# A state-space scan on Trainium2: rows of B and C by DMA, half of u on TensorE, a shorter delta stage and norm

## The diff under test

The rows of B and C are computed for four chunks in one bank (32 partitions each), stored to DRAM, and loaded back by DMA spread over all partitions, four states at a time in two buffers (C 1 MB, the left half of B 0.5 MB for each group). A chunk's 512 columns are split in a left and a right half of 256. VectorE forms u's first 192 left columns (dx read from PSUM), GpSimd the other 64; TensorE forms the right half as a product of the turned dx with a diagonal of B, which ScalarE makes from the identity. VectorE scans left and right in two operations; each reads one operand from PSUM. dx is formed by GpSimd a chunk ahead. In the delta stage the bfloat16 parts go, wd1's output is computed twice side by side so that wd2's two products use different 64 rows, and VectorE clamps a chunk ahead. In the first norm one VectorE operation gives the normalised rows, and ScalarE instead of GpSimd adds the residual.

```diff
+                    ve.tensor_scalar(more[:, h], rstd[:, h], 1.0, None, ALU.add)
+                    ve.scalar_tensor_tensor(less[:, h], mean[:, h], -1.0, rstd[:, h], ALU.mult, ALU.mult).then_inc(scales, 1)
...
+                        scale = rr if rms else rstd
                         for j in range(TPC):
                             t = c * TPC + j
-                            ins = ve.tensor_scalar((xc[:, k] if rms else rows(c))[:, j, :], g.X[:, t, :], mean[:, t:t + 1], rstd[:, t:t + 1],
+                            ins = ve.tensor_scalar(rows(c)[:, j, :], g.X[:, t, :], mean[:, t:t + 1], scale[:, t:t + 1],
                                                    ALU.subtract, ALU.mult)
-                        if not rms:
-                            ins.then_inc(rows_ready, 1)
-                        else:
-                            ins.then_inc(centred, 1)
-                            ve.wait_ge(centred, c + 1)
-                            over = rr[:, c * TPC:(c + 1) * TPC].rearrange("p (a o) -> p a o", o=1).broadcast_to([P, TPC, D])
-                            ve.tensor_tensor(rows(c), xc[:, k], over, ALU.mult).then_inc(rows_ready, 1)
+                        ins.then_inc(rows_ready, 1)
...
-                    pool.tensor_tensor(rr[:, h], b[:, h], g.neghalf[:, h], ALU.pow).then_inc(rr_ready, 1)
-                def add_residual(part):
-                    for c in range(part * PT // TPC, (part + 1) * PT // TPC):
-                        tiles = slice(c * TPC, (c + 1) * TPC)
-                        pool.wait_ge(centred, c + 1)
-                        pool.tensor_tensor(g.X[:, tiles, :], g.X[:, tiles, :], xc[:, c % R], ALU.add).then_inc(kept, 1)
-                steps = (root, root_of_square, add_residual) if rms else (root,)
+                    pool.tensor_tensor(b[:, h], b[:, h], g.neghalf[:, h], ALU.pow).then_inc(rooted, 1)
+                    pool.wait_ge(rooted, part + 1)
+                    pool.tensor_tensor(rr[:, h], b[:, h], rstd[:, h], ALU.mult).then_inc(rr_ready, 1)
+                steps = (root, root_of_square) if rms else (root,)
...
+                    if rms:
+                        if c % (PT // TPC) == 0:
+                            act.wait_ge(scales, c // (PT // TPC) + 1)
+                        for t in range(c * TPC, (c + 1) * TPC):
+                            act.activation(g.X[:, t, :], g.X[:, t, :], ACT.Identity, scale=more[:, t:t + 1], bias=less[:, t:t + 1])
...
+        dx = sb("dx", [P, 2, H, CH])
+        cb = sb("cb", [P, 2, GS, CH])
+        bb = sb("bb", [P, 2, GS, LEFT])
+        bT = sb("bT", [P, NC * RIGHT * NS])
...
+        def load_b(sp, k):
+            sp.dma_start(bb[:, k % 2], g.b_dram[k // GS, k % GS].rearrange("(o n) t -> o n t", o=1).broadcast_to([P, GS, LEFT])).then_inc(b_in[k % 2], 16)
+        def load_c(sp, k):
+            at = k // GS * 2 * NS + NS + k % GS * GS
+            sp.dma_start(cb[:, k % 2], g.c_dram[at:at + GS, :].rearrange("(o n) t -> o n t", o=1).broadcast_to([P, GS, CH])).then_inc(c_in[k % 2], 16)
...
+                    for q in range(2):
+                        sp.wait_ge(bcopied, q + 1)
+                        sp.dma_start(g.c_dram[q * P:(q + 1) * P, :], bcs[:, q, :]).then_inc(bstored[q], 16)
+                        for k in range(QC):
+                            sp.dma_start(g.b_dram[q * QC + k].rearrange("a n t -> (a n) t"), bcs[2 * NS * k:2 * NS * k + NS, q, 0:LEFT]).then_inc(bstored[q], 16)
+                        sp.wait_ge(bstored[q], 16 * (QC + 1))
+                        if q == 0:
+                            for k in range(2):
+                                load_b(sp, k)
+                                load_c(sp, k)
...
                         for h in range(H):
-                            ins = pe.matmul(bank_1[r][0:DD, :], g.w("wd1T")[:, h * DD:(h + 1) * DD], xs[:, h, bass.ts(c, CH)],
+                            ins = pe.matmul(bank_1[r], g.w("wd1T")[:, h * P:(h + 1) * P], xs[:, h, bass.ts(c, CH)],
                                             start=(h == 0), stop=(h == H - 1))
                         ins.then_inc(d1, 1)
+                    def rows_bc(q):
+                        for h in range(H):
+                            for k in range(QC):
+                                rows = slice(2 * NS * k, 2 * NS * (k + 1))
+                                ins = pe.matmul(bank_bc[q][rows, :], g.w("wbcT")[:, h * P + 2 * NS * k:h * P + 2 * NS * (k + 1)],
+                                                xs[:, h, (q * QC + k) * CH:(q * QC + k + 1) * CH],
+                                                start=(h == 0), stop=(h == H - 1), skip_group_check=True)
+                        ins.then_inc(bc, 1)
+                    def turn_b(q):
+                        pe.wait_ge(bcopied, q + 1)
+                        for j in range(RIGHT):
+                            ins = pe.transpose(bank_bc[q][:, j * P:(j + 1) * P], bcs[:, q, LEFT + j * P:LEFT + (j + 1) * P], g.ident)
+                        ins.then_inc(bturned, 1)
                     def step(c, r, last):
                         pe.wait_ge(d1c, c + 3)
                         pe.wait_ge(dl, c + 1)
                         for h in range(H):
-                            ins = pe.matmul(bank_2[r][h], g.w("wd2T")[0:DD, h * P:(h + 1) * P], t1[:, r, :], start=True, stop=True)
+                            rows = slice(h * DD, (h + 1) * DD)
+                            ins = pe.matmul(bank_2[r][h], g.w("wd2T")[rows, :], t1[rows, r, :], start=True, stop=True)
                         ins.then_inc(d2, 1)
                         if not last:
                             narrow(c + 1, 1 - r)
-                        pe.wait_ge(rest, c + 1)
-                        for h in range(H):
-                            ins = pe.matmul(bank_bc[r], g.w("wbcT")[:, h * P:(h + 1) * P], xs[:, h, bass.ts(c, CH)],
-                                            start=(h == 0), stop=(h == H - 1))
-                        ins.then_inc(bc, 1)
...
+                    rows_bc(0)
+                    for r in range(2):
+                        step(r, r, False)
+                    rows_bc(1)
+                    for q in range(2):
+                        turn_b(q)
...
+                    def take_bc(q):
+                        act.wait_ge(bc, q + 1)
+                        act.activation(bcs[:, q, :], bank_bc[q], ACT.Copy).then_inc(bcopied, 1)
+                    def take_bT(q):
+                        act.wait_ge(bturned, q + 1)
+                        for j in range(RIGHT):
+                            src = bank_bc[q][:, j * P:(j + 1) * P].rearrange("p (k n) -> p k n", k=QC)[:, :, 0:NS]
+                            out = bT[:].rearrange("p (c j n) -> p c j n", c=NC, j=RIGHT)[:, q * QC:(q + 1) * QC, j, :]
+                            act.activation(out, src, ACT.Copy)
...
+                    def step(c, r, last):
+                        if not last:
+                            clamp(c + 1, 1 - r)
                         ve.wait_ge(ln_, c + 1)
...
+                    pool.wait_ge(dl, 3)
+                    pool.tensor_tensor(dx[:, 0], delta[:, :, 0:CH], xs[:, :, 0:CH], ALU.mult)
...
+            MINE = LEFT * 3 // 4
+            uL = sb2("uL", [P, SR, H, LEFT])
+            hst = sb2("hst", [P, LR, 2, H * LEFT])
+            hc = sb2("hc", [P, LR, H, CH])
+            decR = sb2("decR", [P, SR, H * LEFT])
+            diag = sb2("diag", [P, SR, RIGHT, P])
+            dxT = sb2("dxT", [P, 2, RIGHT, H * P])
+            dxL = g.bank[0][:, 0:H * MINE].rearrange("p (h t) -> p h t", h=H)
+            bank_t, bank_u, decL, bank_y = g.bank[1], g.bank[2:4], g.bank[4:6], g.bank[6:8]
...
+            AHEAD, TURN_AT = 2, 9
...
+                    for k in range(2, NC * GS):
+                        done = GS * (k - 1)
+                        sp.wait_ge(uready, done)
+                        sp.wait_ge(upool, done)
+                        load_b(sp, k)
+                        sp.wait_ge(hcready, done + LR)
+                        load_c(sp, k)
...
+                    def right(c, r, n):
+                        if n == 0:
+                            pe.wait_ge(tcopied, c + 1)
+                        pe.wait_ge(spread, c * NS + (n + 1))
+                        pe.wait_ge(hready, c * NS + (n + 1 + LR - SR))
+                        for j in range(RIGHT):
                             for h in range(H):
...
+                                at = h * LEFT + j * P
+                                ins = pe.matmul(bank_u[n % SR][:, at:at + P], dxT[:, r, j, h * P:(h + 1) * P], diag[:, n % SR, j, :],
+                                                start=True, stop=True, skip_group_check=True)
+                        ins.then_inc(uright, 1)
+                    def sum_up(c, n):
+                        if n == 0:
+                            pe.wait_ge(yout, c + 1)
+                        pe.wait_ge(hcready, c * NS + (n + 1 + LR))
+                        for h in range(H):
```

(185 more changed lines are left out.)

121 lines of the change are left out of this document (27 added, 94 removed).

## The computation

```python
x = x + _L0_attn_ref(_layernorm(x, axis=-1), ...)      # first of six sub-layers
# _L0_attn_ref(resid, ...): E = 256 channels, N = 16 states, D_DELTA = 64
x = resid * lax.rsqrt(jnp.mean(resid * resid, -1, keepdims=True) + EPS) * norm_w
skip, xe = x @ skip_w.T, x @ in_w.T
xs = silu(causal_depthwise_conv(xe, conv_w, 4 taps) + conv_b)
delta = jax.nn.softplus(xs @ wd1.T @ wd2.T + wd2_b)
A = -jnp.exp(A_log)
Bm, Cm = xs @ wb.T, xs @ wc.T
def step(h, inp):
    d_l, b_l, c_l, x_l = inp
    h = jnp.exp(d_l[:, :, None] * A) * h + (d_l * x_l)[:, :, None] * b_l[:, None, :]
    return (h, jnp.einsum('ben,bn->be', h, c_l))
_, ys = lax.scan(step, h0, (delta, Bm, Cm, xs))
y = (ys + xs * W_D) * silu(skip)
return resid + y @ out_w.T
```

## Baseline

| | before |
|---|---|
| median of three runs | 1679.97 us (1677.22 to 1685.69) |
| the profiled execution's own time | 1681.72 us |
| its span in the profile | 1680.4 us |
| recurrence: first to last scan start | 135.4 to 562.6 us, 128 scans |
| delta stage: first to last operation writing `dl_xb` | 83.8 to 125.9 us |
| 300 to 400 us, busy: PE / DVE / ACT / POOL | 83.66 / 99.32 / 60.48 / 91.60 us |
| 100 to 120 us, busy: PE / DVE / ACT / POOL | 20.00 / 14.87 / 8.46 / 8.81 us |
| granted TensorE clock, 300 to 400 us | 0.97 |
| data moved by DMA, 200 to 560 us | 0 GB/s |

### Profiler output for the unedited kernel

One profiled execution on the slowest core, in us unless ns is written; L12 is line 12 of the kernel. 1 busy time (PEld: TensorE's weight loads), 2 busy tenths in 40 slices (PEclk: granted clock), 3 DMA queues, 4 the chain that ended last, 5 costly groups with the idle time before them and its releaser, 6 DMA issues. The chain is left out here.

```text
span 1680.4 us, 24697 instructions
## 1 busy us (share of the span) xinstructions
PE 1211.9 (72%) x6457; PEld 730.6 (43%) x6480; DVE 1161.5 (69%) x2519; ACT 717.4 (43%) x1690; POOL 848.8 (51%) x750
## 2 busy tenths in 40 slices
PE   2596788887888857888639955999999628622763
PEld 1132222222222343566626634788787315521542
DVE  7779999999999663666553356476675786757223
ACT  1546556555565324666213323555665215200321
POOL 6037889888898424556227731233332450100774
PEclk9898999999999977999659976799997659655896
DMA  3000000000000030000511220000000020200114
GB/s 135 25 1 0 1 0 0 0 0 0 0 0 0 0 121 2 1 0 1 204 24 49 48 69 1 1 1 0 0 1 1 1 50 0 91 11 0 49 52 130
DMA packets 37422, 44.90 MB, mean 27 GB/s; under 512 B 3986, under 2 KB 33042, under 8 KB 36210
## 3 DMA queue, kind: packets, MB, share of 16 engines
q1 hardware_dynamic: 23602, 29.11, 5.4%
q0 software_dynamic: 5312, 10.89, 2.7%
q10 hardware_dynamic: 8448, 4.20, 0.8%
HBM read 30.48 MB, written 13.70 MB: 26 GB/s over the span
## 5 line engine op out<-in xcount | busy, mean ns | idle before, releaser
L620 POOL TENSOR_TENSOR rec_hc<-rec_hst,rec_cb 128x1024 f32<-128x1024 f32 x128 | 301.8, 2358 | 58.0 <-DVE rec_hst L575 57.6
L575 DVE TENSOR_TENSOR_SCAN rec_hst<-ps,rec_u 128x1024 f32<-128x1024 f32 x128 | 291.6, 2278 | 0.3 <-POOL rec_u L611 0.3
L512 PE MATMUL ps<-rec_hc,wts 128*128 128x512 f32 x512 | 266.7, 645 | 16.0 <-DVE scan_xs L582 13.0
L531 ACT ACTIVATE ps<-scan_delta,scan_negA 128x504 f32 x256 | 164.8, 675 | 172.8 <-DVE rec_hst L575 172.8
L1182 PE MATMUL ps<-lstm_h,wts 128*128 (+1 forms) x1024 | 147.2, 292 | 11.6 <-DVE lstm_h L1370 11.1
L1182 PEld LDWEIGHTS ps<-lstm_h,wts 128*128 128x128 f32 x1024 | 138.2, 207 | 26.6 <-issue 14.2
L512 PEld LDWEIGHTS ps<-rec_hc,wts 128*128 128x128 f32 x512 | 94.5, 201 | 120.3 <-issue 81.7
L212 POOL TENSOR_TENSOR n_rstd<-n_a,neghalf 128x8 f32<-128x8 f32 x24 | 40.5, 1689 | 186.1 <-DVE n_a L165 186.1
L562 DVE TENSOR_TENSOR rec_u<-rec_dx,ps 128x768 f32<-128x768 f32 (+1 forms) x128 | 123.0, 961 | 3.1 <-PE ps L498 1.5
L1129 POOL TENSOR_TENSOR rw_raw<-rw_kept,rw_xz 128x128 f32<-128x128 f32 (+1 forms) x80 | 32.2, 402 | 179.1 <-DVE rw_xz L1363 177.2
L243 PE MATMUL ps<-wts,n_xr 128*128 128x128 f32 x128 | 33.7, 428 | 95.3 <-DVE n_xr L187 64.8
(11 more groups left out here) (376 smaller groups left out, 2869.4 us busy)
## 6 DMA issues: line engine op xcount, KB each, us to landing
sw_w<-in_w SPq DMA_DIRECT2D x2, 2048.0 KB
wts<-in_packed SPq DMA_DIRECT2D x1, 2548.0 KB, 10.6
X<-in_x SPq DMA_DIRECT2D x4, 512.0 KB, 6.4
ctxT<-in_ctxT SPq DMA_DIRECT2D x1, 2048.0 KB, 8.3
results<-zero SPq DMA_DIRECT2D x8, 256.0 KB, 7.6
sw_b<-in_b SPq DMA_DIRECT2D x1, 2048.0 KB
rows<-sw_rows ACTq DMA_DIRECT2D x8, 256.0 KB, 7.8
sw_rows<-results SPq DMA_DIRECT2D x8, 256.0 KB, 4.7
```

Source lines behind the costliest of these rows:

```text
L512: ins = pe.matmul(bank_y[h], g.ident, hc[:, n % LR, h * CH:(h + 1) * CH], start=(n == 0), stop=(n == NS - 1))
L531: ins = act.activation(later(dec[n % SR][:, h, :]), later(delta[:, h, bass.ts(c, CH)]), ACT.Exp, scale=negA[:, h * NS + n:h * NS + n + 1])
L575: ve.tensor_tensor_scan(hst[:, n % LR, :], dec[n % SR].rearrange("p h t -> p (h t)"), u[:, n % LR, :], 0.0, ALU.mult, ALU.add).then_inc(hr ...
L620: pool.tensor_tensor(three(hc[:, n % LR, :]), three(hst[:, n % LR, :]), over_h(cb[:, n % LR, :]), ALU.mult).then_inc(hcready, 1)
```

## Measured

The kernel now needs 2.6% less time.

The changed kernel takes 1640.32 us (median of four, 1637.24 to 1641.63) beside 1682.83 us of the kernel before on the same chip: ratio 0.974, 95% interval 0.9692 to 0.9788. The profiled spans are 1639.4 and 1680.4 us.

| stretch | before, us | after, us | change |
|---|---|---|---|
| start to the projection's first product (first norm) | 40.9 | 35.4 | -5.5 |
| projection to the first product of the delta stage | 36.5 | 36.6 | +0.1 |
| delta stage to the first scan | 58.0 | 48.1 | -9.9 |
| first to last scan start | 427.2 | 398.6 | -28.6 |
| step: the same, by 127 | 3.364 | 3.139 | -0.225 |

A forecast was written before the change was run, and what follows sets the result against it. The prediction took VectorE, with hardly a gap, to bound the recurrence, with GpSimd coming level after, and TensorE to fill the delta stage. Gains of 33, 13 and 5 us sum to 51, so 1629 us; no range, slower case about 1695 us.

The forecast's parts named there:

- 51 us were forecast: Whole kernel: the gains of recurrence, delta stage and first norm sum to 51 us, so 1629 us.
- The recurrence, 33 us forecast: Recurrence, 128 steps at 3.36 us: VectorE's smaller product and dx leaving it give back about 33 us.
- 2.8 to 3.0 us a step: Recurrence after the change: VectorE some 2.8 us a step, GpSimd 2.95, TensorE near 3.0.
- settle near 3.1: Recurrence: three engines that wait for each other at 2.8 to 3.0 us should settle near 3.1 us a step.
- dx taken from VectorE: Recurrence: dx, 3.27 us a chunk on VectorE, leaves it; GpSimd takes some 2.3 us of dx per chunk.
- TensorE near 3.0 us a step: Recurrence: TensorE loses row broadcasts, gains four 128-column products (eight passes, about 1.0 us); with 2.0 us of summing, near 3.0.
- The delta stage, 13 us forecast: Delta stage, about 50 us: TensorE drops from six 512-column products a chunk to about three, VectorE loses two operations; 13 us.
- The first norm, 5 us forecast: First norm: eight 0.69 us products and the wait behind them go, 5 us.
- The slower case, row loads under 110 GB/s: Recurrence: loads of 1.5 MB per four steps under 110 GB/s, step over 3.6 us, kernel about 1695 us; no chance given.

## Review

### Why the prediction held, and where its terms were off

- **Main cause.** The change makes the kernel 42.5 us faster (51 us were forecast), and 28.6 us of it comes from the recurrence. There VectorE and GpSimd, which both worked without a gap in most steps of a chunk, both got fewer columns of u to form: an undisturbed step fell from 3.05 to 2.84 us, which is 27 us in 127 steps. With those two shares cut in the kernel before and nothing else (part of u is then not formed), the recurrence lost 32.1 us, and the kernel 35. With VectorE's share cut alone the recurrence lost 5.8 us, since GpSimd's 2.36 and 0.73 us then filled a step of 3.00. What GpSimd's relief alone brings was not run.
- **The recurrence, 33 us forecast, 28.6 measured.** The forecast took VectorE for the limit of the kernel before and GpSimd for one that only comes level through the change. In fact GpSimd's product of the states with C and its share of u already filled the undisturbed step before. For the kernel after it put the engines at 2.8 to 3.0 us a step and let them settle near 3.1, without working out what their waits cost. The mean measured 3.139, so 3.1 was a lucky sum of two parts: undisturbed steps of 2.84 us, and 4.8 to 6.4 us a chunk on top. Most of that is two stalls a chunk, in which VectorE waits (30.9 us in all, 1.6 of them ahead of the first scan). In one, ScalarE stands in order at its copy of the turned (transposed) dx until TensorE has turned it, 3.2 us in four chunks and 4.7 to 4.8 us in three, and forms no decays: with the copy two states later 15.5 us of the recurrence went. In the other, GpSimd forms dx in one 2.36 us operation and is late with its share of u: with dx left out, 19.2 us went. The two figures overlap by about 5 us, because without GpSimd's dx the three long waits of ScalarE went too: behind that dx TensorE waits 2.15 us for GpSimd, in three chunks its granted clock then falls from 2.4 to 1.2 GHz, and its four summing passes take 3.34 to 3.63 us instead of 1.98.
- **dx taken from VectorE: no gain shown.** The forecast counted its 3.27 us a chunk as work that leaves. It was one part work (1.23 us where GpSimd was idle) and two parts waiting for GpSimd: with 16 columns in place of 1024 it still took 2.22 us and ended with GpSimd's operation. In the kernel after, GpSimd's dx brings the stalls above, and what a chunk holds beyond its undisturbed steps, 5.6 us before, is 4.8 to 6.4 us after.
- **TensorE near 3.0 us a step.** It was busy 89.2 of 100 us, 2.80 a step of 3.139; eight passes of the 128-column product took 1.05 us against 1.0 forecast. In undisturbed steps its sums begin when GpSimd's product ends, so it follows GpSimd. Once a chunk it does hold the others up, by the late turning of dx.
- **The delta stage, 13 us forecast, 9.9 measured.** The forecast let TensorE's work fall from six 512-column products a chunk to about three. The paired 64-row products take 1.13 us a chunk instead of 1.98, and with the 1.98 of the first product that is three in effect; the rows of B and C add 0.5 us a chunk. No working was given for the 13 us. A chunk went from 5.69 to 4.05 us, which would be 13.1 us in eight chunks. TensorE no longer sets it, but a ring: the second product (1.13), VectorE's clamp (1.41) and its maximum (1.40), for whose end the next second product waits 1.0 us. The term left out is that the rows of B and C, now formed for four chunks at once, stand in the way twice: their 16 passes take 2.91 us, at a granted clock of 0.56, ahead of the first second product, which comes 2.1 us later after the stage's start than before; and in the third chunk they and the turning of B stretch 4.05 to 6.64 us.
- **The first norm, 5 us forecast, 5.5 measured.** With the old norm put back into the changed kernel, the projection's first product came 6.2 us later and the first scan 4.6 us later.
- **The slower case, row loads under 110 GB/s,** didn't come: 126 GB/s flowed between 300 and 400 us, 1 MB landed in 4.6 and 0.5 MB in 3.6 us, and no engine's wait ended at them.

### What to carry to other kernels

Read the undisturbed step from the timeline before sizing a gain from the mean, and do it for every engine: where two are level, relief of one moves little (here 5.8 us, where relief of both moved 32.1). What is done once a chunk belongs where the engine that does it neither stands in order behind another engine nor is the one that sets the step; behind such a stall, look at the granted clock of TensorE too. An operation whose mean is far above that of others of its size is to be looked at beside what ran on GpSimd at that time.

### What the runs showed of the hardware

- In the recurrence and the first norm, a VectorE product with both operands in SBUF, begun while a GpSimd product or sum ran, ended only after it: dx at 289.62 us took 3.28 us with GpSimd's 2.35 us operation begun at 289.46, and 1.23 us in its first chunk, with GpSimd idle. Products and scans with one operand in PSUM kept their length beside the same GpSimd operations (0.93 and 2.28 us). The old norm shows it with 8 columns, beside GpSimd's residual (two operations, 2.64 us from 25.40 us on):

```profile
25.61 1.23 DVE L171 TENSOR_TENSOR n_b<-n_rstd 128x8 f32<-128x8 f32 x1
26.88 1.19 DVE L172 TENSOR_TENSOR n_b<-n_b,n_var 128x8 f32<-128x8 f32 x1
28.09 0.17 DVE L173 TENSOR_SCALAR n_b<-n_b 128x8 f32<-128x8 f32 x1
```

  The Trainium skill, page "SBUF — State Buffer", section "Who interferes with whom", states that a VectorE instruction with two SBUF inputs and a GpSimd instruction that reads SBUF take turns, the later one blocked until the first is done; these traces agree for GpSimd's products and sums, with 2.22 us for 16 columns. They don't for GpSimd's power operations, which read SBUF too: in the kernel before, the same 8-column VectorE product took 0.16 us at 14.40 us, in the middle of a power operation that the profile shows from 13.08 us for 1.63 us.
- TensorE's granted clock fell from 2.4 to 1.2 GHz in three of seven chunks of the recurrence after, each time just after TensorE had waited 2.15 us for GpSimd, and was back within 4 us; in the other four chunks the same wait was not followed by a fall. With the dx of GpSimd left out, and with it that wait, the clock stayed at 2.4 GHz from 126 to 511 us.
- Four 512-column products of 32 output columns each ran side by side on TensorE: 16 passes took 1.93 us at a granted clock of 1.00, as long as 4 passes of 128 output columns (1.98 us). The Trainium skill, page "TensorEngine Tiling (Array Packing)", section "Tiling Modes", lists 128×32 as four tiles that work independently; the trace agrees.
- A scan of 512 columns took 1.19 to 1.21 us and one of 1024 columns 2.28, so halving it costs about 0.13 us a step.
